# Multiplying the low part of a matrix tile behind the high part of the next one

## What was changed

From substep 9 on, TensorE multiplies the high part of a substep first and then the low part of the substep before; the low part of substep 8 is thus the first to come late, and that of the last substep before the tail is multiplied after the loop. The bank, the weights and the flags of a substep are looked up by its number. The place of a high part is given back by `hi_used`, together with `sub_lo` (VectorE has read the place), and `sub_used` gives back only the place of a low part, for which VectorE now waits.

```diff
--- before.py
+++ after.py
@@ -33,6 +33,7 @@
     RAWS = 10
     RAWS1 = 14
     S0 = 2 * NG * NB
+    LO_BEHIND = 8
 
     ctx = ExitStack()
     with ctx:
@@ -93,6 +94,7 @@
         bias0_ready = sem("bias0_ready")
         sub_hi = sem("sub_hi")
         sub_lo = sem("sub_lo")
+        hi_used = sem("hi_used")
         sub_used = sem("sub_used")
         part_copied = sem("part_copied")
         part_added = sem("part_added")
@@ -405,7 +407,8 @@
                 if n in plus_cols:
                     act.wait_ge(plus_ready, plus_n[n] + 1)
                 if sub_before[n] is not None:
-                    act.wait_ge(sub_used, sub_before[n] + 1)
+                    act.wait_ge(sub_lo, sub_before[n] + 1)
+                    act.wait_ge(hi_used, sub_before[n] + 1)
                 if accum is None:
                     act.activation(sub_hi_of(n), sub_raw(n), ACT.Copy).then_inc(sub_hi, 1)
                 else:
@@ -548,6 +551,8 @@
                 if n + PLUS_AHEAD in plus_cols:
                     plus(n + PLUS_AHEAD)
                 dve.wait_ge(sub_hi, n + 1)
+                if sub_before[n] is not None:
+                    dve.wait_ge(sub_used, sub_before[n] + 1)
                 dve.tensor_tensor(sub_lo_of(n), sub_raw(n), sub_hi_of(n).bitcast(F32), ALU.subtract).then_inc(sub_lo, 1)
 
             def first_bn(b0, b1):
@@ -792,17 +797,37 @@
         @block.tensor
         def _(pe):
 
-            def products(n, hi_w, lo_w, bank, start, stop):
-                hi_a, lo_a = sub_hi_of(n), sub_lo_of(n)
+            def operands(n):
+                if n < S0:
+                    r, _, _, k, first, last = seq[n]
+                    return h_hi[0][:, k, :], h_lo[0][:, k, :], run_ps[r % 3], first, last
+                sweep, g, k = passes[n - S0]
+                src = SET_OF[sweep - 1]
+                return h_hi[src][:, k, :], h_lo[src][:, k, :], banks_of(sweep, g), k == 0, k == NB - 1
+
+            def hi_products(n):
+                hi_w, lo_w, bank, start, _ = operands(n)
                 pe.wait_ge(sub_hi, n + 1)
                 for weights in (hi_w, lo_w):
                     for half in range(2):
-                        pe.matmul(bank[half][:, :], weights, hi_a[:, half * GW:(half + 1) * GW],
-                                  start=start and weights is hi_w, stop=False)
+                        last = pe.matmul(bank[half][:, :], weights, sub_hi_of(n)[:, half * GW:(half + 1) * GW],
+                                         start=start and weights is hi_w, stop=False)
+                last.then_inc(hi_used, 1)
+
+            def lo_products(n):
+                hi_w, _, bank, _, stop = operands(n)
                 pe.wait_ge(sub_lo, n + 1)
                 for half in range(2):
-                    last = pe.matmul(bank[half][:, :], hi_w, lo_a[:, half * GW:(half + 1) * GW], start=False, stop=stop)
+                    last = pe.matmul(bank[half][:, :], hi_w, sub_lo_of(n)[:, half * GW:(half + 1) * GW],
+                                     start=False, stop=stop)
                 last.then_inc(sub_used, 1)
+
+            def products(n):
+                hi_products(n)
+                if n > LO_BEHIND:
+                    lo_products(n - 1)
+                if n < LO_BEHIND:
+                    lo_products(n)
 
             def tail_products(n, hi_w, lo_w, bank, half, stop):
                 cols = slice(half * GW, (half + 1) * GW)
@@ -855,7 +880,7 @@
                 last.then_inc(z_ready, 1)
 
             for n in range(S0):
-                r, _, _, k, first, last = seq[n]
+                r, _, _, k, first, _ = seq[n]
                 if first and r >= 3:
                     copied, added = drained(r - 3)
                     pe.wait_ge(part_copied, copied)
@@ -865,12 +890,11 @@
                     for i, (b0, _) in enumerate(FIRST):
                         if k == b0:
                             pe.wait_ge(h_ready, i + 1)
-                products(n, h_hi[0][:, k, :], h_lo[0][:, k, :], run_ps[r % 3], first, last)
+                products(n)
                 first_layer(n)
 
             for n in range(S0, len(substeps) - TAIL):
                 sweep, g, k = passes[n - S0]
-                src = SET_OF[sweep - 1]
                 if k == 0:
                     if bank_before[sweep, g] is None:
                         pe.wait_ge(part_added, drained(len(runs) - 3 + g)[1])
@@ -879,11 +903,12 @@
                         pe.wait_ge(prod_ready, prod_of(bs, 2 * bg + 1) + 1)
                 if g == 0 and k % GB == 0:
                     pe.wait_ge(h_ready, split_n(sweep - 1, k // GB) + 1)
-                products(n, h_hi[src][:, k, :], h_lo[src][:, k, :], banks_of(sweep, g), k == 0, k == NB - 1)
+                products(n)
                 first_layer(n)
                 if n in PASS_WEIGHTS:
                     sweep, q = PASS_WEIGHTS[n]
                     finish(sweep, q // 2, q % 2)
+            lo_products(len(substeps) - TAIL - 1)
             bank = banks_of(SWEEPS, NG - 1)
             hi_set, lo_set = h_hi[SET_OF[SWEEPS - 1]], h_lo[SET_OF[SWEEPS - 1]]
             for half in range(2):
```

## The computation

```python
def _layernorm(x, axis=-1, eps=1e-05):
    m = jnp.mean(x, axis=axis, keepdims=True)
    v = jnp.var(x, axis=axis, keepdims=True)
    return (x - m) / jnp.sqrt(v + eps)

def reference(x, adj, ...):          # x: 4096 x 128, adj: 4096 x 4096, both f32
    h = jnp.maximum(_layernorm(x, axis=-1), 0.0)
    x = x + _L0_gnn_ref(h, adj, L0_gnn_W_in, L0_gnn_W_out)   # (A/deg) h W_in + (A.T/deg') h W_out
    h = jnp.maximum(_layernorm(x, axis=-1), 0.0)
    x = x + _L1_gnn_ref(h, adj, L1_gnn_W, L1_gnn_b)          # twice: swish(A h W + b)
    h = jnp.maximum(_layernorm(x, axis=-1), 0.0)
    x = x + _L2_gnn_ref(h, adj, L2_gnn_W, L2_gnn_b)          # relu(D (A + I) D h W + b)
    h = jnp.maximum(_layernorm(x, axis=-1), 0.0)
    x = x + _L3_gnn_ref(h, adj, L3_gnn_W, L3_gnn_b)          # relu(D (A + I) D (h W) + b)
    return x
```

## The kernel as it stood

| what | value |
|---|---|
| time, median of 3 | 1113.02 us (1112.81 to 1114.36) |
| profiled execution: its time, its span | 1112.82 us, 1111.0 us |
| TensorE (PE) busy, of the span | 1094.4 us, 99% |
| VectorE (DVE) busy | 1045.5 us, 94% |
| ScalarE (ACT) busy | 918.9 us, 83% |
| GpSimd (POOL) busy | 57.4 us, 5% |
| chain that ended last | PE 83%, DVE 14%, ACT 1%, POOL 1% |
| granted TensorE clock | 0.999 |
| HBM traffic | 367 GB/s over the span |

### Its profile

One profiled execution on the slowest core, in us unless ns is written; L12 is line 12 of the kernel. 1 busy time (PEld: TensorE's weight loads), 2 busy tenths in 40 slices (PEclk: granted clock), 3 DMA queues, 4 the chain that ended last, 5 costly groups with the idle time before them and its releaser, 6 DMA issues.

```text
span 1111.0 us, 14659 instructions
## 1 busy us (share of the span) xinstructions
PE 1094.4 (99%) x4992; PEld 908.3 (82%) x4992; DVE 1045.5 (94%) x1443; ACT 918.9 (83%) x1304; POOL 57.4 (5%) x46
## 2 busy tenths in 40 slices
PE   6999999999999999999999999999999999999998
PEld 5888888888888888888888888888887877878886
DVE  7899998999999999989989899999989999999997
ACT  7899998798788688888787788888888988887774
POOL 2000000000000000000000021121111121110000
PEclk9999999999999999999999999999999999999999
DMA  9999999999998999999999999999999999999992
GB/s 344 409 409 407 403 399 359 355 397 409 364 373 310 357 409 409 409 390 356 353 377 399 373 348 361 368 353 372 359 383 329 389 349 344 378 371 401 354 366 107
DMA packets 113834, 408.35 MB, mean 368 GB/s; under 512 B 12640, under 2 KB 13920, under 8 KB 113760
## 3 DMA queue, kind: packets, MB, share of 16 engines
q1 hardware_dynamic: 113760, 407.42, 96.7%
HBM read 405.27 MB, written 2.10 MB: 367 GB/s over the span
## 4 chain that ended last, share of the span: by engine, by line
PE 83%; DVE 14%; ACT 1%; issue 1%; POOL 1%; DMA 1%; SPq 0%; ACTq 0%
PE bank L800 53%; PE bank L804 27%; DVE a_lo L551 11%; PE bank L821 3%; DVE stats L609 1%; DMA raw<-in_adj_t_dram 1%; DVE x_sb L699 0%; DVE zt L690 0%; DVE h_lo L602 0%; POOL std L392 0%; PE bank L811 0%; DVE raw L545 0%; ACT a_hi L412 0%; DVE mv L613 0%; POOL act_raw L378 0%
## 5 line engine op out<-in xcount | busy, mean ns | idle before, releaser
L551 DVE TENSOR_TENSOR a_lo<-raw,a_hi 128x1024 fp32r<-128x1024 f32 x560 | 657.4, 1218 | 31.9 <-ACT a_hi L410 14.0
L800 PE MATMUL bank<-a_hi,h_hi 128*128 128x512 f32 x1400 | 436.5, 393 | 9.0 <-ACT a_hi L412 9.0
L410 ACT ACTIVATE a_hi<-raw 128x1024 fp32r<-128x1024 f32 x368 | 379.4, 1056 | 73.3 <-PE bank L804 64.9
L804 PE MATMUL bank<-a_lo,h_hi 128*128 128x512 f32 x1400 | 433.3, 391 | 3.3 <-DVE a_lo L551 3.2
L800 PE MATMUL bank<-a_hi,h_lo 128*128 128x512 f32 x1400 | 432.2, 390 | 0.0
L804 PEld LDWEIGHTS bank<-a_lo,h_hi 128*128 128x128 f32 x1400 | 262.2, 188 | 62.4 <-DVE a_lo L551 8.1
L800 PEld LDWEIGHTS bank<-a_hi,h_hi 128*128 128x128 f32 x1400 | 260.0, 188 | 60.6 <-issue 9.0
L800 PEld LDWEIGHTS bank<-a_hi,h_lo 128*128 128x128 f32 x1400 | 263.4, 188 | 55.4
L412 ACT ACTIVATE a_hi<-raw 128x1024 fp32r<-128x1024 f32 x192 | 201.8, 1054 | 23.3 <-PE bank L804 10.4
L551 DVE TENSOR_TENSOR a_lo<-acc,a_hi 128x1024 fp32r<-128x1024 f32 x144 | 170.7, 1217 | 6.0 <-ACT a_hi L410 4.4
L410 ACT ACTIVATE a_hi<-acc 128x1024 fp32r<-128x1024 f32 x144 | 147.6, 1059 | 24.6 <-PE bank L804 23.4
(11 more groups left out here) (77 smaller groups left out, 410.8 us busy)
## 6 DMA issues: line engine op xcount, KB each, us to landing
raw<-in_adj_t_dram SPq DMA_DIRECT2D x496, 512.0 KB, 6.7
acc<-in_adj_t_dram SPq DMA_DIRECT2D x144, 512.0 KB, 6.2
raw<-in_adj_dram SPq DMA_DIRECT2D x128, 512.0 KB, 7.9
out_dram<-x_sb SPq DMA_DIRECT2D x7, 256.0 KB, 5.1
x_sb<-in_x_dram SPq DMA_DIRECT2D x3, 512.0 KB, 9.1
x_sb<-in_x_dram SPq DMA_DIRECT2D x2, 256.0 KB, 3.1
out_dram<-x_sb SPq DMA_DIRECT2D x2, 128.0 KB, 1.7
w_sb<-in_L_gnn_W_dram SPq DMA_DIRECT2D x3, 64.0 KB, 9.0
```

The source lines that it names most:

```text
L410: act.activation(sub_hi_of(n), sub_raw(n), ACT.Copy).then_inc(sub_hi, 1)
L551: dve.tensor_tensor(sub_lo_of(n), sub_raw(n), sub_hi_of(n).bitcast(F32), ALU.subtract).then_inc(sub_lo, 1)
L800: pe.matmul(bank[half][:, :], weights, hi_a[:, half * GW:(half + 1) * GW], start=start and weights is hi_w, stop=False)
L804: last = pe.matmul(bank[half][:, :], hi_w, lo_a[:, half * GW:(half + 1) * GW], start=False, stop=stop)
```

## Measured

The edit hardly moved the run time (-0.17%).

The changed kernel took 1110.81 us (median of 22 runs, 1109.15 to 1112.46) against 1112.78 us before (22 runs, 1112.04 to 1114.36): 1.97 us less, ratio 0.9983 with a 95% interval of 0.9977 to 0.9989. The profiled execution took 1111.62 us, its span is 1109.8 us. In the changed kernel a high part is line 813 (L813), a low part L821, the subtraction L556, the multiplication by weights L846.

The account below looks back on a forecast made before the run. TensorE sets the pace at 1.36 us per substep, so only its stalls for low parts can be won. Of 2.75 us (0.68, 1.48, 0.59), 2.4 us come off: 1113.0 - 2.4 = 1110.6 us, between 1109.4 and 1112.3.

Parts of the forecast that it names:

- The step that carries it: At TensorE's low parts: the 0.91 us of the next high part is done before TensorE asks for a low part.
- the lead: Where VectorE falls behind: up to 1.36 us more, from the 0.91 us high part and places free 0.45 us earlier.
- those stalls are all that can be won: Whole kernel: no work moves between engines, so only TensorE's waits for low parts, 3.2 us in six, can be won.
- The size of the stalls, 2.75 us from three places: TensorE's stalls: 0.68 us from 49.12 to 64.76 us, 1.48 us at 854.61 and 0.59 us at 973.36 us.
- the lead covers most of a stall of 1.48 us at 854 us: Third sweep, 854.61 us: most of TensorE's 1.48 us covered, since VectorE catches up with ScalarE before the later wait.
- the lead covers the 0.59 us at 973 us: Third sweep, 973.36 us: TensorE's wait of 0.59 us for a low part is covered.
- places of high parts coming free 0.45 us earlier add to the lead: Places of high parts: free earlier by the low pair's 0.45 us, raising 0.91 us to up to 1.36 us.
- 0.68 us between 49 and 65 us are won: From 49.12 to 64.76 us: eleven substeps took 15.64 us against 14.96 us at 1.36 us each; the lost 0.68 us is covered.
- later copies of finished banks and VectorE's wait for the place of a low part cost nothing: Copies 1.36 us later, VectorE's wait a substep longer: both have several substeps of lead, so nothing was added.
- The way in which it could end not faster: Third sweep bound by VectorE's own work: 0.9 us used up, later copies take the rest, 1112.5 us; chance within 0.2% 0.43.

## Afterwards

### Why the prediction was right

The prediction was 2.4 us less, the measured difference is 1.97 us (0.11% to 0.23%). The step that carries it held; several terms beside it did not, and that the sum came so near is in part luck: the stalls were larger than counted, and the lead took a smaller part of them. Two terms first. "Late starts" are the gaps between the starts of consecutive matmuls beyond the undisturbed 0.227 us, added up; the third sweep is the stretch from 800 to 1000 us. There VectorE falls behind, since beside the low parts it adds the identity to diagonal tiles and normalizes features, and for the latter it needs a result from GpSimd whose addition of 128 x 4 numbers is now and then slow: 3.96 us instead of 1.09 us, and VectorE then waits 1.18 us.

- **The main cause: TensorE asks for a low part one high part later, and that shortens its stalls in the third sweep, where VectorE falls behind.** Without the additions of the identity TensorE started no matmul late in the third sweep, and the old and the new order took 1107.74 and 1107.82 us: the change had nothing to win. With the additions moved so that GpSimd was not slow in the traced executions, the new order cut the late starts there from 3.31 to 1.83 us and the median time from 1111.00 to 1110.02 us (eight of the ten times with the new order lie below all eleven with the old one). In the changed kernel itself the late starts are 3.28 us against 4.58 us before, with one slow addition on GpSimd in each.
- **That those stalls are all that can be won: right, as far as one trace tells.** Without the additions the old order ran 4.65 us faster than the kernel before on the same chip (1112.39 us), and the late starts of the kernel before in the third sweep add up to 4.58 us in its traced execution.
- **The size of the stalls, 2.75 us from three places: too small.** I added idle times, and these begin at modelled ends of matmuls; and of the 3.2 us in six waits that the profile before gave I took only two waits, 2.07 us. The starts show 4.58 us in the third sweep alone, with further stalls of 0.5 to 0.7 us at 911, 916 and 932 us that I had not counted.
- **That the lead covers most of a stall of 1.48 us at 854 us: gone in the trace, but not for that reason.** That stall came from one slow addition on GpSimd. In the traced execution of the changed kernel the slow addition fell 61 us later, and a stall of 1.44 us followed there. The lead makes such a stall shorter but does not cover it: with the old order and separate semaphores GpSimd was slow at the later place too, and the stretch from 910 to 916 us lost 2.34 us there, where the changed kernel lost 1.72 us.
- **That the lead covers the 0.59 us at 973 us: wrong.** By the starts that stall went from 0.87 to 0.64 us. The lead is mostly used up by then. With GpSimd not slow, the new order cut the late starts from 850 to 917 us from 1.55 to 0.35 us, but those at 932 us only from 0.70 to 0.67 and those at 973 us from 0.88 to 0.62 us. At 907 us a low part lay ready 0.67 us longer than in the old order before TensorE took it; behind the stall at 915 us it was only 0.14 us longer at 928 us and 0.37 us at 969 us.
- **That places of high parts coming free 0.45 us earlier add to the lead: not seen in the third sweep.** With the order changed and one semaphore as before, the late starts there were 3.21 us, against 3.28 us with the whole change. With the semaphores alone the time was 1113.56 us, not below that of the kernel before, and the stall behind a slow addition on GpSimd was 1.73 us, against 1.75 us in the kernel before. ScalarE does wait less for TensorE, 55.4 us against 88.2 us, but VectorE was behind ScalarE there, so an earlier high part met a busy VectorE.
- **That 0.68 us between 49 and 65 us are won: not shown.** That stall is gone in the changed kernel's trace, but also in the traces of two kernels with the old order (the semaphores alone; no additions of the identity). From 22 to 800 us the late starts came to 0.19, 0.34, 0.94 and 1.41 us in the four traced kernels with the old order, and to 0, 0.34, 1.21 and 1.22 us in the four with the new one; all of them lie before 230 us, ahead of the first addition of the identity. With the new order TensorE waits there for a high part, which it now wants 0.45 us earlier.
- **That later copies of finished banks and VectorE's wait for the place of a low part cost nothing: nearly right.** ScalarE waits 20.3 us for finished banks instead of 9.6 us. Once this reached TensorE: the multiplication by weights at 939.75 us in the changed kernel started 0.26 us late, behind a copy of its bank, a cost that the sum left out. VectorE waited once for a place, 0.5 us.
- **The way in which it could end not faster**, one long stretch bound by VectorE in which the lead is used up at once, came in part: three stalls stay in the third sweep. It did not decide the outcome: the late starts from 850 to 917 us went from 2.83 us before to 1.72 us.

What stays open: about 1.0 us of the 1.97 us is the lead as measured where GpSimd was not slow. Whether the rest comes from the lead where GpSimd is slow, or from its being slow less often, can't be told, because only profiled executions show how often it was (once before, once after). And whether the separate semaphores win anything is not settled by the times: the changed order with one semaphore gave a ratio of 0.9995 (0.9986 to 1.0003) to the kernel before, the whole change 0.9983 (0.9977 to 0.9989). The intervals overlap and were taken beside different runs of the kernel before, but the first is also what a theory had forecast in which the semaphores are half of the gain, and no trace shows where that half would lie.

### What to carry to other kernels

When an engine with 99% busy time still waits for a slower helper now and then, let it do the next work that is ready before it asks for the late result: the lead pays where the helper falls behind (here 1.3 to 1.5 us of 3.3 to 4.6 us of late starts, most of it at the first stalls of the stretch), and nothing where it does not (1107.74 and 1107.82 us). Measure such stalls by the starts of instructions against the undisturbed distance, not by idle times behind modelled ends. Removing the helper's extra work there was worth more than twice as much as the change: 4.65 us without the identity's additions, though that leaves them out of the result. Merely moving six of these additions ahead of the handover to GpSimd, with the same work, took 1.51 us off the old order by the medians (1112.51 to 1111.00 us; ratio 0.9988, 0.9979 to 0.9997).

### What the runs showed of the hardware

GpSimd's addition of 128 x 4 numbers took 1.08 to 1.29 us in most places and 3.96 to 3.97 us in some. In the four traced kernels with the additions of the identity in their old places there are eight places where such additions stood between VectorE's subtractions: five took 3.96 to 3.97 us, three 1.29 us, and all others, and all without these additions or with them moved away, at most 1.09 us. In its slow form it ended 0.05 to 0.06 us after the last subtraction queued on VectorE, at a moment when VectorE itself was waiting for GpSimd. It was not bound to a place: of the two places in the third sweep where it can happen, it came at the first in the kernel before, at the second in the changed one, and at both with the old order and separate semaphores. The two kernels without the additions ran from 1107.36 to 1108.57 and from 1107.45 to 1108.02 us (5 runs each), the kernel before on the same chip from 1110.34 to 1114.21 us (21 runs).

The Trainium skill, page "SBUF — State Buffer", section "SBUF: two separate sides", says that VectorE and GpSimd share a pair of ports that one instruction holds to its end, among others a VectorE instruction with two inputs in SBUF against a GpSimd instruction that reads SBUF. The trace agrees: the subtractions have two such inputs, and GpSimd's addition ends right behind one of them, fast or slow. The same section of the Trainium skill has the one that comes second wait until the other's instruction ends; here, in the slow form, GpSimd missed the ends of two subtractions and ended only behind the third, when VectorE itself was waiting for it. Which of the two gets the ports when VectorE's instructions follow one another is not told there.
